# Re-cutting the opening stage and the layer borders of an eight-core feed-forward kernel

## The edit

The first norm of chunk 0 is taken by halves of 512 tokens, so that x is loaded in halves. The sums of x and of its square share one PSUM bank. The mean, its square and the bf16 root come from ScalarE; VectorE makes the variance. The bias becomes columns by eight one-row matmuls in place of a trip through DRAM. The residual (weight, bias and add) is two VectorE instructions on PSUM, and the bf16 casts of the sum move to ScalarE; GpSimd has no part in the first stage. The second norm of chunk 0 is taken after two attention tiles of chunk 1 in place of four; that of chunk 1 after the second feed-forward unit, with its centring at units 3 to 6 in place of 1 to 4. In the feed-forward units the sums of weight blocks 3 and 4 move to the unit that uses them, and the sums 1 and 2 of the next group move ahead of the eviction of product 7. The T sums for h1 are cut from three pieces to nine (chunk 0) or sixteen (chunk 1). The first unit of h1, h2 and w3 has its own order of products, with products 5 and 4 in the second half of a bank. The reload of spilled tiles at borders is cut in two.

```diff
+ORDER_FIRST = (1, 3, 2, 6, 5, 7, 4)
+OPENS_FIRST = {1: 1, 2: 1, 6: 6, 7: 6, 4: 6, 5: 3, 3: 3}
+SECOND_BANK = (5, 4)
+def first(n):
+    return n % NU in (16, 32, 48)
+H1_PARTS = ({8: (0, 2), 9: (2, 4), 10: (4, 6), 11: (6, 8), 12: (8, 10), 13: (10, 12), 14: (12, 13), 15: (13, 15),
+             16: (15, 16)},
+            {pr: (pr - 1, pr) for pr in range(1, 17)})
+SPILL_PARTS = ((0, 8), (8, 15))
...
         @block.sync
+            e.dma_start(out=brow, in_=biasr).then_inc(s_brow, 16)
             for i in range(ND):
                 e.dma_start(out=w_raw(i), in_=wT[i * P:(i + 1) * P, :]).then_inc(s_wl[i], 16)
+            for h in range(2):
+                for i in range(ND):
+                    e.dma_start(out=half(x_t(0, i), h), in_=xT[i * P:(i + 1) * P, h * HT:(h + 1) * HT]
+                                ).then_inc(s_x0l[h][i], 16)
...
         @block.gpsimd
-                    e.tensor_tensor(x_t(c, o), x_t(c, o), t_tmp(c, o), ADD).then_inc(g_x1, 1)
...
         @block.tensor
-            stats(1, 0)
-            for o in range(6):
-                attn(0, o)
-            stats(1, 1)
+            bias_columns()
+            norm(1, 0, 0)
+            for o in range(3):
+                if o == 2:
+                    norm(1, 0, 1)
+                wait_banks(("H0", o))
+                attn_half(0, o, 0)
+            for o in range(3):
+                attn_half(0, o, 1)
+            for o in range(3, 6):
+                attn(0, o)
+            norm(1, 1, 0)
+            norm(1, 1, 1)
             attn(0, 6)
             attn(0, 7)
-            for o in range(4):
-                attn(1, o)
-            stats(2, 0)
-            for o in range(4, 8):
+            attn(1, 0)
+            attn(1, 1)
+            norm(2, 0, 0)
+            norm(2, 0, 1)
+            for o in range(2, 8):
                 attn(1, o)
...
         @block.vector
-            def weighted(c, o):
-                e.tensor_tensor(t_tmp(c, o), bank(("H", c, o))[:, :], r1(c), MUL).then_inc(v_t, 1)
-            def cast2(c, o):
-                e.tensor_copy(xb2(c, o), x_t(c, o)).then_inc(v_xb2, 1)
+            def residual(c, o):
+                h = bank(("H", c, o))
+                e.tensor_tensor(h[:, :], h[:, :], root1(c), MUL).then_inc(v_t, 1)
+                e.scalar_tensor_tensor(x_t(c, o), h[:, :], bias_sb[:, o:o + 1], x_t(c, o), ADD, ADD).then_inc(v_x1, 1)
...
             def first_layer(c, pr):
                 e.tensor_tensor(u2_big(c), B[:, :], s1_big(c), ADD).then_inc(v_u2, 1)
+                if pr % 2 == 0:
+                    weight_sum(group_of(n), 3)
...
+                if pr % 2 == 0:
+                    weight_sum(group_of(n), 4)
+                else:
+                    weight_sum(group_of(n) + 1, 1)
+                    weight_sum(group_of(n) + 1, 2)
                 e.wait_ge(s_pe, PE_AT["P", n, 7])
...
             def hidden(n):
                 e.tensor_tensor(u2_h, B, s1_h, ADD).then_inc(v_u2, 1)
+                weight_sum(q, 3)
+                weight_sum(q, 4)
...
-            e.wait_ge(s_const, 96)
             e.memset(cst[:, 0:1], EPS)
...
         @block.scalar
+            def cast2(c, o):
+                e.wait_ge(v_x1, ND * c + o + 1)
+                e.activation(xb2(c, o), x_t(c, o), AF.Copy).then_inc(a_cast, 1)
+                square(2, c, o)
```

More of the change, by code:

```diff
@@ L455, in refill @@
                 load(q + 2, 3)
-            e.wait_ge(s_xl[0][ND - 1], 16)
+            e.wait_ge(s_pe, PE_AT["LN", 1, 1, 1])
             for b in (2, 3, 0, 1):
                 load(0, b)
[L460 to L463, removed]
-                    e.tensor_tensor(x_t(c, o), x_t(c, o), t_tmp(c, o), ADD).then_inc(g_x1, 1)
[L465 to L468, removed]
+            e.wait_ge(s_pe, PE_AT["LN", 2, 0, 1])
+            for b in (2, 3, 0, 1):
+                load(1, b)
             for c in range(NCH):
@@ L533, in chain_ready @@
             def chain_ready(n, p):
-                if p in OPENS:
+                if p == opener(n, p):
                     wait_banks(("P", n, p))
+                elif first(n) and p in SECOND_BANK:
+                    pass
                 elif p == 2:
@@ new lines, in _ @@
+            e.wait_ge(s_pe, PE_AT["BIAS",])
+            e.tensor_copy(bias_sb[:, :], bank(("BIAS",))[:, 0:ND]).then_inc(v_bias, 1)
+            for i in range(2):
+                cast(0, i, 1)
+            for i in range(ND):
+                center_half(i, 0)
+            variance(1, 0, 0)
+            for i in range(2, ND):
+                cast(0, i, 1)
+            for i in range(3):
+                cast(1, i, 0)
+            for i in range(ND):
+                center_half(i, 1)
+            variance(1, 0, 1)
@@ new lines, in _ @@
+            for i in range(3, ND):
+                cast(1, i, 0)
+            e.wait_ge(v_bias, 1)
+            for o in range(6):
+                residual(0, o)
+            for i in range(ND):
+                center(1, 1, i)
+            for h in range(2):
+                variance(1, 1, h)
+            residual(0, 6)
+            residual(0, 7)
+            residual(1, 0)
+            residual(1, 1)
+            e.wait_ge(v_wcum, ND)
+            for k in (1, 2):
+                weight_sum(0, k)
@@ L929, in _ @@
+            e.wait_ge(v_x1, ND)
+            for h in range(2):
+                variance(2, 0, h)
+            for i in range(ND):
+                center(2, 0, i)
+            done = 0
+            for o in (2, 3, 4):
+                residual(1, o)
+                for i in range(done, (2, 5, 8)[o - 2]):
+                    scaled(0, i)
+                done = (2, 5, 8)[o - 2]
+            residual(1, 5)
             x_sums(0)
-            cast2(1, 7)
+            residual(1, 6)
+            residual(1, 7)
@@ L1060, in _ @@
                     if c == 0 and pr == 0:
-                        roots(2, 1)
+                        for o in range(5, ND):
+                            cast2(1, o)
+                    if c == 0 and pr == 1:
+                        for h in range(2):
+                            mean_of(2, 1, h)
+                    if c == 0 and pr == 2:
+                        for h in range(2):
+                            root(2, 1, h)
                 for i in range(16, 48):
```

586 lines of the change are left out of this document (335 added, 251 removed).

## The program it belongs to

```python
x = x + block_cumsum_1024(layernorm(x) @ W.T + bias)       # x: 8 x 2048 x 1024
n = layernorm(x)                                            # no gain, no shift
h = silu((n @ w1.T) * s1) * ((n @ w2.T) * s2)               # 1024 -> 4096
h = gelu((h @ h1.T) * sh1)                                  # 4096 -> 4096, ternary weights
h = gelu((h @ h2.T) * sh2)                                  # 4096 -> 4096
x = x + (h @ w3.T) * s3                                     # 4096 -> 1024
```

## Where the time went without the edit

| | |
|---|---|
| runs of before, lowest / median / highest | 2445.07 / 2780.19 / 2808.38 us |
| profiled execution, own time / span | 2445.5 / 2444.0 us |
| PE (matmul) busy | 2249.2 us, 92% |
| DVE (VectorE) busy | 1167.2 us, 48% |
| ACT (ScalarE) busy | 451.1 us, 18% |
| POOL (GpSimd) busy | 414.1 us, 17% |
| matmul starts / first feed-forward product starts | 39.22 / 154.70 us |

### One profiled run, no edit

One profiled execution on the slowest core, in us unless ns is written; L12 is line 12 of the kernel. 1 busy time (PEld: TensorE's weight loads), 2 busy tenths in 40 slices (PEclk: granted clock), 3 DMA queues, 4 the chain that ended last, 5 costly groups with the idle time before them and its releaser, 6 DMA issues.

```text
span 2444.0 us, 28366 instructions; the slowest of 8 cores (2420.4 to 2444.0 us)
## 1 busy us (share of the span) xinstructions
PE 2249.2 (92%) x10036; PEld 1004.9 (41%) x10240; DVE 1167.2 (48%) x1196; ACT 451.1 (18%) x631; POOL 414.1 (17%) x500
## 2 busy tenths in 40 slices
PE   2967788999999899999899988899999899999989
PEld 1323333444444344444344433344444344444434
DVE  6878766333333533333465777533333443333364
ACT  2632332111111111111101333111111111111100
POOL 1423444010000000101001544210101000000000
PEclk9889998999999999999999999999999999999999
DMA  9233433554646545555786334554545545454575
GB/s 242 104 69 50 97 66 70 107 110 85 114 81 116 138 90 104 95 100 100 182 167 117 72 67 76 101 105 90 110 85 114 141 83 112 87 107 92 120 160 129
DMA packets 86429, 259.93 MB, mean 106 GB/s; under 512 B 11282, under 2 KB 26642, under 8 KB 85012
## 3 DMA queue, kind: packets, MB, share of 16 engines
q0 software_dynamic: 50688, 184.57, 42.2%
q1 hardware_dynamic: 34738, 73.42, 10.1%
q10 hardware_dynamic: 866, 0.11, 0.0%
HBM read 408.01 MB, written 34.61 MB: 181 GB/s over the span
## 4 chain that ended last, share of the span: by engine, by line
PE 77%; DMA 9%; DVE 6%; issue 4%; POOL 2%; ACT 1%; SPq 0%; DVEq 0%; another core or an unknown queue 0%; POOLq 0%; ACTq 0%
PE ps L609 65%; PE ps L563 10%; DMA sl<-sp 2%; DMA outT<-tmp 2%; DVE sl L653 1%; DMA raw<-w 1%; POOL sl L482 1%; PE ps L522 1%; DMA sp<-tmp 1%; DMA sl<-xT 1%; POOL sl L479 1%; DMA tmp<-x1d 1%; DVE sl L746 1%; DMA raw<-h1w 1%; PE ps L503 1%
## 5 line engine op out<-in xcount | busy, mean ns | idle before, releaser
L609 PE MATMUL ps<-sl,raw 128*128 128x512 bf16 x4519 | 1021.9, 381 | 52.2 <-DVE tmp L817 28.5
L609 PE MATMUL ps<-sl,sums 128*128 128x512 bf16 x3384 | 769.5, 381 | 3.9 <-issue 0.2
L609 PEld LDWEIGHTS ps<-sl,raw 128*128 128x128 bf16 x4608 | 452.3, 98 | 599.7 <-issue 63.2
L609 PEld LDWEIGHTS ps<-sl,sums 128*128 128x128 bf16 x3456 | 339.4, 98 | 411.8 <-issue 7.4
L563 PE MATMUL ps<-sl,raw 128*128 128x512 bf16 x1003 | 245.5, 394 | 81.5 <-DVE sl L746 51.3
L442 POOL DMA_DIRECT2D raw<-h2w x128 | 67.5, 530 | 725.5 <-PE ps L609 676.6
L563 PEld LDWEIGHTS ps<-sl,raw 128*128 128x128 bf16 x1024 | 98.3, 100 | 222.7 <-issue 122.6
L563 PE MATMUL ps<-sl,sums 128*128 128x512 bf16 x753 | 177.2, 382 | 3.9 <-DVE sums L693 1.9
L442 POOL DMA_DIRECT2D raw<-h1w x128 | 67.9, 534 | 615.3 <-PE ps L609 587.7
L802 DVE TENSOR_TENSOR tmp<-ps,tmp 128x512 f32<-128x512 f32 x64 | 44.3, 692 | 245.4 <-PE ps L609 233.1
L1009 ACT ACTIVATE sl<-ps,sh_sb 128x512 bf16<-128x512 f32 x64 | 44.0, 687 | 601.4 <-PE ps L609 582.0
(11 more groups left out here) (80 smaller groups left out, 1182.9 us busy)
## 6 DMA issues: line engine op xcount, KB each, us to landing
raw<-h1w POOLq DMA_DIRECT2D x128, 512.0 KB, 7.8
raw<-h2w POOLq DMA_DIRECT2D x128, 512.0 KB, 7.7
raw<-w POOLq DMA_DIRECT2D x64, 512.0 KB, 9.7
raw<-w3w POOLq DMA_DIRECT2D x32, 512.0 KB, 9.3
sp<-tmp SPq DMA_DIRECT2D x120, 128.0 KB, 8.1
sl<-sp SPq DMA_DIRECT2D x8, 1920.0 KB, 12.2
sl<-xT SPq DMA_DIRECT2D x16, 512.0 KB, 24.2
x1d<-sl SPq DMA_DIRECT2D x16, 512.0 KB, 3.2
```

The costliest lines, as they stand in the source:

```text
L609: m = e.matmul(bank_of(n, p)[:, 0:HT], lhs(q, p)[:, k * P:(k + 1) * P], opnd(c, layer_of(i), RHS[p], k), start=(p in OPENS and k == 0), st ...
```

## On the chip

Change in run time: -3.1%.

The changed kernel takes 2368.8 us (median of four runs, lowest 2368.14). The ratio of its time to that of the kernel before is 0.9692, 95% interval 0.9663 to 0.9720: faster by 3.1%, 75 us. In the runs that show 2780 and 2808 us before and 2622 us after, the cores of one die had a lower granted clock; the comparison leaves such runs out.

The account below looks back on a forecast made before the run. TensorE, busy 2249.2 of 2444.0 us, was taken to bound the kernel, so gains could come only from its waits: 10 + 22 + 33 + 32 = 97 us less, from 2445 to 2348 us, range 2315 to 2392.

Parts of the forecast that it names:

- five waits: TensorE's waits: 39.2 us at the start, 19.3 in the first stage, 51.3 in the gated layer, 28.5 and 15.9 at borders.
- The start: Before the first statistics: VectorE's 17.39 us constant wait dropped and only half of x needed; 10 us less.
- The attention stretch: First stage, before the first feed-forward product: GpSimd's add gone, casts on ScalarE, norm two tiles earlier; 22 us less.
- The gated layer: 51.3 us in 16 waits for u2: VectorE's side work, cut and spread, fits between the products; 33 us less.
- The borders: 28.5 and 15.9 us in six waits: another product order gives T sums two more products of time; 32 us less.
- The rival named: Weight sums hold TensorE at each of 88 weight groups, 1.9 us each, adding 167 us: 2515 us; chance of slower 0.04.

## Afterwards

### Why the prediction had the direction right and one of its four terms wrong

The forecast was 2348 us, 97 us less than the 2445 us of the kernel before, in a range of 2315 to 2392 us; measured were 2368.8 us, 75 us less, inside the range and 21 us above the forecast. The forecast was a sum of four terms, one for each place where TensorE waited. They are compared below on the mean of the eight cores, where the gain is 79.7 us. A stretch is the time between two points of the program; the waits in it are the times in which TensorE stood idle for another engine.

**What bounds the kernel.** The forecast said that TensorE's work stays, that nearly all of its 195 idle us stand in five waits, and that the gain can come only from these. The five add up to 154 us. Shorter waits are 62.5 us of the gain (167.3 to 104.8 us on the mean core). The other 17 us the forecast had put at nothing: the same matmuls took less time, with the mean granted clock on the slowest core at 0.988 in place of 0.973. On the six cores whose matmul records are complete TensorE's busy time fell from 2258.4 to 2244.9 us; that the busy times on the two pages agree (2249.2 and 2247.5 us) comes largely of the 204 records that the page before lacks.

**The start, forecast 10 us, measured 19.0 us.** The mechanism was right, the size was taken too small. With VectorE's wait for the small constants put back alone, the first attention product came 11.5 us later (44.2 against 32.7 us), because eight weight scans of 17.5 us in a row queue behind that wait. The other 7.5 us lie with the rest of the new start (halved loads, the norm by halves, the bias by matmuls, the mean on ScalarE, and constants that landed 2.4 us earlier in the run with the wait than in the kernel before), which no run separated. The forecast's 10 us would have put the first statistics at 29 us; they began at 24.7 us.

**The attention stretch, forecast 22 us, measured 20.9 us (101.6 to 80.7 us).** The total was right by luck, as most of the reasons given for it were wrong. The forecast named the residual leaving GpSimd, the casts moving to ScalarE and the earlier norm. With the residual add on GpSimd again the stretch was 77.6 us, with the casts on VectorE 80.9 us, with the norm two tiles later 84.4 us, and with all three 88.5 us: together they give 7.8 of the 20.9 us. Even of these, 5.5 us come back: the changed kernel leaves two residuals of chunk 1 for the gated layer, which on chunk 0 takes 250.8 us, and 245.3 us with all three undone. The remaining 13.1 us were not isolated by a run. The rows of the two kernels have two candidates of that size. Before, the eight centrings of the second norm stood two to a tile, and four of them took 2.83 us beside GpSimd's add, with 0.68 us for the others, 14 us in all; now all eight stand in one row of 4.89 us, with no GpSimd add beside them, and they stood so in the run with all three back too. And from the norm's last matmul to VectorE's next work on a tile (mean, square, variance and copy of the root before; mean and root on ScalarE now) it took 6.2 us (121.5 to 127.7) and now takes 2.1 us (91.6 to 93.7). The two differences, 9.1 and 4.1 us, make the 13 us; but that they are the rest is argued from rows, not shown.

**The gated layer, forecast 33 us, measured 12.5 us (6.3 + 6.2 on the two chunks).** This is the step that failed: the forecast said that VectorE's weight sums and T sums, cut into pieces and spread, fit between the products, so that most of the 51.3 us of waits for u2 (the eviction of product 6) would go. The waits did not go, they changed their names: on the slowest core 23.7 us for the eviction of product 7, 13.2 us for weight sum 3 and 7.5 us for weight sum 4 in place of the 51.3 us, and on the mean core all waits of the layer add up to 58.2 us in place of 59.1. Two things were overlooked there. A small piece is dear: three T sums cost VectorE 3.6 us a tile in single tiles, against 1.3 us in large pieces. Of the 42 small sums on chunk 1, 41 start while a GpSimd multiplication runs and take 0.66 to 1.42 us; the one that does not takes 0.42 us. The large pieces start beside one too, but there are six of them. VectorE's busy time in the layer on chunk 1 went from 157.6 to 186.8 us. And VectorE works in program order, so work moved away from one eviction stands ahead of another.

What the layer did gain, 11.6 of its 12.5 us, is matmuls at a higher granted clock, which the forecast did not have. On chunk 1 every core of the kernel before had a wait of 10.2 and one of 7.0 us, and the clock was 0.95 to 0.96; in the changed kernel six cores had none over 1.5 us, with nearly the same sum, at 1.00, and took 215.3 to 216.9 us in place of 222.7 to 225.8. The other two had waits of up to 2.9 and 4.3 us, at 0.98 and 0.99, and took 224.8 and 221.0 us. That the shorter single waits are what kept the clock up is read from these traces; no run changed only that. The two halves of this change are tied to each other: with the weight sums alone back in their old places the kernel took 46 us more on the mean core (ratio to before 0.9866 in place of 0.9692), about half of it waits and half slower matmuls, while with the T sums alone in large pieces it took the same (0.9668), with 28 us less work on VectorE on chunk 1. So small pieces without the new places are a loss, and with them no better than large pieces.

**The borders, forecast 32 us, measured 27.3 us (12.2 + 15.1).** Right in mechanism: the six waits at the borders fell from 39.6 to 8.9 us on the mean core (44.4 to 8.8 us on the slowest), 30.7 us. With only the old product order back they were 25.3 us, so the order gives about half of that and the split reloads and T sums with the moved weight sums the other half. What the forecast did not see is a new wait in w3: a tile is stored out and reloaded into its place, and the reload comes too late for the next unit, 4.9 to 18.7 us on a core (9.4 us on the mean), against 0 to 5.6 us with the old order. It took 9 of the 31 us back, and 5.9 us of matmuls at a higher clock, not forecast either, made part of that good. On the slowest core the new wait is longest.

**The rival named, weight sums holding TensorE at each group, 2515 us.** It did not come in h1, h2 and w3, where the waits for sums 3 and 4 are absent; in the gated layer it did, with 13.2 and 7.5 us on the slowest core, far under the 167 us that it would have needed.

**The main cause of the measured outcome** is that TensorE stands idle 62.5 us less on the mean core: 40 us ahead of the first feed-forward product (19.1 at the start, 21.1 in the attention stretch), 21.4 us in h1 to w3 and 0.9 us in the gated layer. Another 17 us are matmuls in less time at a higher granted clock, 11.6 of them in the gated layer. The largest single part that a run isolates is VectorE's first instruction no longer waiting for constants: 11.5 us earlier start, 8.3 us on the mean core. Next is the product order at the borders, 7.7 us on the mean core and nothing that the time shows. The placing of the gated layer's weight sums is worth 46 us, but mostly against the cost of the small T pieces that came with it, so the pair gives 12.5 us. Open stay the 7.5 us of the start and the 13.1 us of the attention stretch.

### What to carry to other kernels

On an engine that works in program order, ask for every piece of side work which eviction it now stands ahead of, not whether the engine has room in total: 28 us less work on VectorE changed nothing, and weight sums in another place cost 46 us. Count the longest single wait beside the sum of the waits: in the gated layer of chunk 1 the same 20 us, on most cores in pieces of 1.5 us or less, went with matmuls that took 5.8 us less. When a stage is near the length of its main engine, undoing one cause at a time shows little (-3.1, +0.2 and +3.7 us), so undo them together as well (+7.8 us), and look at the stretch behind, which here gave 5.5 us of that back. Before comparing TensorE's busy time on two pages, compare the number of matmul records with that of the weight loads. With a time that is that of the slowest of eight cores, compare stretches on the mean of the cores too: 8.3 and 7.7 us were seen there that the ratio did not tell from nothing.

### What the runs showed of the hardware that was not expected

Cutting VectorE sums of two SBUF operands into single tiles beside a busy GpSimd nearly trebled their cost, 1.3 to 3.6 us a tile for the three sums. One instruction of 128x512 took 1.0 to 1.4 us on the mean, and 0.42 us the one time that it did not start beside GpSimd.

A wait of a few microseconds can cost more than its length, when the granted clock is lower behind it. Two stretches of 10 us in the changed kernel, gated layer of chunk 1 (window, sum, busy us and count of PE, PEld, DVE, ACT and POOL, then the granted clock, 0.83 and 1.00, the share of DMA and GB/s):

```profile
1364.00:1374.00 10.00, 7.63 (x29) 3.15 (x29) 7.23 (x9) 3.46 (x5) 4.61 (x4) 0.83 0.00 1
1394.00:1404.00 10.00, 8.84 (x41) 3.92 (x42) 8.82 (x10) 3.78 (x6) 6.61 (x7) 1.00 0.00 0
```

and the products in them:

```profile
1366.47 5.20 PE L622 MATMUL ps<-sl,raw 128*128 128x512 bf16 x16 [2.37 <-DVE tmp L834]
...
1394.79 3.61 PE L622 MATMUL ps<-sl,raw 128*128 128x512 bf16 x16 [1.37 <-DVE tmp L834]
```

After a wait of 2.37 us sixteen matmuls took 5.20 us, partly at the lower of the two levels (1.2 GHz in place of 2.4), after one of 1.37 us they took 3.61 us at full clock. The first wait cost 1.6 us more than its length, the second nothing more.
